# Four row blocks loaded into free adjacency columns, with the second pair's copies, first packing and the last pair's work reordered

**Trace summary.** How to read it: one execution, slowest core, us unless ns; L and a number is a source line. 1 busy time by engine, 2 the same in 40 slices (tenths; PEclk the granted TensorE clock), 3 DMA queues, 4 the chain that set the end, 5 groups by cost and what they waited for, 6 DMA issues and landing times. The chain is left out here.

```text
span 919.7 us, 13530 instructions
## 1 busy us (share of the span) xinstructions
PE 875.9 (95%) x5104; PEld 539.4 (59%) x5104; DVE 571.2 (62%) x1548; ACT 451.4 (49%) x605; POOL 120.4 (13%) x246
## 2 busy tenths in 40 slices
PE   1979999998999999999999999999999999999995
PEld 1858888885445455455545554586455555675553
DVE  5556877668976575866766787676334342461557
ACT  2476565656897776958868788653100000000000
POOL 0001001011100120230132012122100000010112
PEclk9989999999999999999999999999999999999999
DMA  9869766600100000010100000000000000000012
GB/s 314 328 221 408 285 224 227 157 2 12 35 13 1 1 13 0 1 12 1 12 1 0 7 1 1 4 1 1 1 1 1 1 1 1 1 1 1 24 46 80
DMA packets 21066, 56.09 MB, mean 61 GB/s; under 512 B 7693, under 2 KB 16523, under 8 KB 17931
## 3 DMA queue, kind: packets, MB, share of 16 engines
q1 hardware_dynamic: 21002, 55.24, 18.0%
HBM read 51.81 MB, written 3.42 MB: 60 GB/s over the span
## 5 line engine op out<-in xcount | busy, mean ns | idle before, releaser
L752 PE MATMUL sum<-adj_t,xs 128*128 128x256 fp8e4 (+1 forms) x1688 | 231.0, 295 | 1.6 <-ACT zt L493 1.6
L855 PE MATMUL sum<-zone,xs 128*128 128x512 f16 (+1 forms) x1092 | 232.3, 364 | 0.0
L752 PEld LDWEIGHTS sum<-adj_t,xs 128*128 128x128 f16 x1688 | 165.9, 99 | 53.1 <-ACT zt L493 1.7
L855 PEld LDWEIGHTS sum<-zone,xs 128*128 128x128 f16 x1092 | 107.0, 98 | 112.8 <-issue 1.0
L1267 DVE TENSOR_TENSOR zone<-zone 128x1024 f16<-128x1024 f32 (+1 forms) x91 | 104.2, 1146 | 98.9 <-ACT zone L507 98.9
L838 PE MATMUL sum<-adj_t,xs 128*128 128x512 fp8e4 (+1 forms) x728 | 160.3, 366 | 3.5 <-DVE xs L1077 3.5
L507 ACT ACTIVATE zone<-zone 128x1024 f16<-128x1024 f32 (+1 forms) x91 | 90.2, 991 | 104.1 <-PE sum L855 86.4
L1257 DVE SCALAR_TENSOR_TENSOR zone<-zone,columns,adj_t 128x512 f32<-128x512 f32 (+1 forms) x182 | 120.9, 705 | 0.3 <-issue 0.2
L838 PEld LDWEIGHTS sum<-adj_t,xs 128*128 128x128 f16 x728 | 71.4, 98 | 78.5 <-DVE xs L1077 3.8
L451 ACT ACTIVATE zone<-slb,columns 128x512 f32<-128x512 f32 (+1 forms) x182 | 114.5, 677 | 0.4
L365 POOL TENSOR_TENSOR little<-little 128x2 f32<-128x2 f32 x52 | 16.5, 318 | 658.8 <-DVE little L1125 405.0
(11 more groups left out here) (156 smaller groups left out, 840.2 us busy)
## 6 DMA issues: line engine op xcount, KB each, us to landing
zone<-in_adj_dram SPq DMA_DIRECT2D x23, 1663.5 KB, 8.5
out_dram<-x SPq DMA_DIRECT2D x6, 512.0 KB, 2.9
x<-in_x_dram SPq DMA_DIRECT2D x2, 1280.0 KB, 7.9
zone<-in_adj_dram SPq DMA_DIRECT2D x2, 832.0 KB, 8.9
zone<-in_adj_dram SPq DMA_DIRECT2D x2, 831.5 KB, 12.1
slb<-sl_rows SPq DMA_DIRECT2D x6, 256.0 KB, 4.4
zone<-in_adj_dram SPq DMA_DIRECT2D x1, 1455.6 KB, 8.4
x<-in_x_dram SPq DMA_DIRECT2D x1, 640.0 KB, 10.5
```

The lines of the kernel that those rows point to most:

```text
L752: ins = mm(bank[:, f, 0:width], parts[:, 2 * q + mi, part, f * P:(f + 1) * P], adj_t[:, 2 * q + mi, start:start + width], start=(is_first ...
L855: ins = mm(PA[:, f, 0:width], xs[:, 2 * q + mi, part, f * P:(f + 1) * P], wr[:, g % WRS, wpart, mi, 0:width], start=(q == 0 and mi == 0 an ...
```

**Old kernel.**

| what | value |
|---|---|
| time, median of 3 runs | 920.58 us |
| time of the profiled execution | 921.68 us |
| span of the profiled execution | 919.7 us |
| granted TensorE clock, mean | 0.992 |
| TensorE matmul busy (PE) | 875.9 us, 95% |
| VectorE busy (DVE) | 571.2 us, 62% |
| ScalarE busy (ACT) | 451.4 us, 49% |
| GpSimd busy (POOL) | 120.4 us, 13% |

**Reference program.**

```python
x = layernorm(x + L0(x, adj))   # adj @ (x @ W per head) + b
x = layernorm(x + L1(x, adj))   # exp-weighted neighbours (adj masks the weights) plus gated adj @ (x @ W_gcnb)
x = layernorm(x + L2(x, adj))   # (adj != 0) @ (x @ W + b) / column sums of adj
x = layernorm(x + L3(x, adj))   # normalised (adj + I) @ ((x @ W1.T + b1) @ W2.T + b2)
```

**Patch.** Row blocks 4 to 7 go to `spare`, which are f32 views of `adj_t` columns that the pairs 4 to 11 fill later, with semaphores of their own and no wait for transposes; each is written as 26 pieces of 128 f32 (512 bytes) per partition. Rows 8 to 11 take the four slots of `raw` after the first two pairs. One more small memset precedes the adjacency loads. In the second pair, ScalarE keeps the steps q < 4 and VectorE the rest; `cast_row(4)` comes after the last of ScalarE's copies; `pack_row(4)` and `pack_row(5)` come at q = 8 and 11; the residual, variances and shift of pair 0 move behind `unpack(2)`. `turn_codes(2)` comes ahead of the last step of the second pair instead of behind it, `turn_codes(3)` at q = 9 instead of 11, `turn_codes(4)` at q = 6 instead of 8. In the last pair, `mask(0)`, `mask(1)`, `x_low(0)` and `low(0)` come ahead of the residual, and the other `x_low` are set between its parts.

```diff
-    DIRECT = 2
+    DIRECT, LATE = 2, 4
+        adj_f = adj_t[:, :, :].bitcast(F32)
+        spare = [adj_f[:, :, (DIRECT + i) * P:(DIRECT + i + 1) * P] for i in range(4)]
...
             def row_block(k, lo=0, hi=N):
-                if k < 2 * DIRECT + 4:
-                    wait(sp, quad_done, Q * (k // 2 - 1) if k > 3 else 0)
-                else:
+                slot = (k + 2) % 4
+                if 4 <= k < 8:
+                    home, arrived = spare[k - 4], spare_loaded[k - 4]
+                    last = N - (NB - 1) * P
+                    sp.dma_start(home[:, 0:NB - 1, :], adj[k * P:(k + 1) * P, 0:N - last].rearrange("p (b m) -> p b m", b=NB - 1)
+                                 ).then_inc(arrived, 16)
+                    sp.dma_start(home[:, NB - 1, 0:last], adj[k * P:(k + 1) * P, N - last:N]).then_inc(arrived, 16)
+                    return
+                if 8 <= k < 12:
+                    sp.wait_ge(quad_done, Q * (k // 2 - 3))
+                if k >= 12:
                     sp.wait_ge(cast_done, k - 2 * DIRECT - 3)
...
+            sp.wait_ge(const_made, 5)
...
+            g.memset(adj_f[:, NB - 1, (DIRECT + 1) * P - 1:(DIRECT + 4) * P:P], 0.0).then_inc(const_made, 1)
...
             def cast_row(k):
...
+                if k < 8:
+                    a.activation(bytes_row[k % 2].rearrange("p c (h n) -> p c h n", h=2),
+                                 spare[k - 4].rearrange("p (c h) n -> p c h n", h=2), ACT.Copy).then_inc(cast_done, 1)
...
-                    if k % 2 == 1:
+                    if k % 2 == 1 if h == 0 else q < LATE:
                         keep(k)
...
-                    if h > 0 and q == 8:
-                        cast_row(2 * DIRECT)
+                cast_row(2 * DIRECT)
                 cast_row(2 * DIRECT + 1)
...
+                next_high(0)
                 high(0)
-                for q in range(0, 4):
+                for q in range(1, 4):
                     next_high(q)
...
-                if DIRECT <= h < HALVES - 1 and q == {2: 11, 3: 8}.get(h, 6):
+                if h == DIRECT - 1 and q == Q - 1:
+                    turn_codes(h + 1)
+                if DIRECT <= h < HALVES - 1 and q == {2: 9}.get(h, 6):
                     turn_codes(h + 1)
                 sum_step(sums0[h % 2], xs, q, h * NARROW, NARROW, q == 0, q == Q - 1)
-                if h == DIRECT - 1 and q == Q - 1:
-                    turn_codes(h + 1)
...
-                    if q == 5:
-                        residual0(0)
-                        variances(0, 0)
-                    if q == 7:
-                        shift_rows(0, 0)
+                    if q == 8:
+                        pack_row(2 * DIRECT)
+                    if q == 11:
+                        pack_row(2 * DIRECT + 1)
...
-                if k % 2 == 0:
+                if k % 2 == 0 if h == 0 else q >= LATE:
                     keep(k)
                 layer0_first(h, q)
-            pack_row(2 * DIRECT)
-            pack_row(2 * DIRECT + 1)
             unpack(DIRECT)
-            for h in range(DIRECT, HALVES):
-                if h == HALVES - 1:
-                    weight_bias(GROUPS[0], GROUPS[1])
+            residual0(0)
+            variances(0, 0)
+            shift_rows(0, 0)
+            for h in range(DIRECT, HALVES - 1):
                 layer0_pair(h)
+            weight_bias(GROUPS[0], GROUPS[1])
+            dots0(HALVES - 3)
+            mask(0)
             mask(1)
+            x_low(xs, 0, Q, XH)
+            low(0)
+            residual0(HALVES - 2)
+            variances(2 * HALVES - 4, 2 * HALVES - 4)
+            x_low(xs, 1, Q, XH)
+            x_low(xs, 2, Q, XH)
+            shift_rows(2 * HALVES - 4, HALVES - 2)
             dots0(HALVES - 2)
-            low(0)
-            for q in range(0, 4):
-                x_low(xs, q, Q, XH)
+            x_low(xs, 3, Q, XH)
```

More of the change, by code:

```diff
@@ L172, in four_graph_layers @@
                                                                   sem("w2_loaded"), sem("wx_loaded"))
+        spare_loaded = [sem(f"spare_loaded{i}") for i in range(4)]
         raw_loaded, half_loaded = [sem(f"raw_loaded{i}") for i in range(4)], [sem("half_loaded0"), sem("half_loaded1")]
@@ L253, in row_block @@
             def row_block(k, lo=0, hi=N):
-                if k < 2 * DIRECT + 4:
-                    wait(sp, quad_done, Q * (k // 2 - 1) if k > 3 else 0)
-                else:
+                slot = (k + 2) % 4
[9 more added lines that the diff above has]
+                if k >= 12:
                     sp.wait_ge(cast_done, k - 2 * DIRECT - 3)
-                slot = (k + 2) % 4
                 if k < NB - 1:
@@ L338, in _ @@
             g.memset(pad[:, :], 0.0).then_inc(const_made, 1)
-            pool.wait_ge(const_made, 4)
+            g.memset(adj_f[:, NB - 1, (DIRECT + 1) * P - 1:(DIRECT + 4) * P:P], 0.0).then_inc(const_made, 1)
+            pool.wait_ge(const_made, 5)
             g.affine_select(out=idf[:, :], in_=idf[:, :], compare_op=ALU.not_equal, fill=1.0, base=0,
@@ L353, in _ @@
             g.memset(cshift[:, :], SHIFT).then_inc(const_made, 1)
-            pool.wait_ge(const_made, 6)
+            pool.wait_ge(const_made, 7)
             g.tensor_copy(idb[:, :], idf[:, :]).then_inc(const_made, 1)
-            pool.wait_ge(const_made, 16)
+            pool.wait_ge(const_made, 17)
             pool.wait_ge(prep_dve, 4)
@@ L387, in _ @@
             g.tensor_scalar(idb[:, :], idb[:, :], EDGE, None, ALU.mult).then_inc(const_made, 1)
-            pool.wait_ge(const_made, 17)
+            pool.wait_ge(const_made, 18)
             g.memset(adj_t[:, :, N:NP], 0.0).then_inc(adj_padded, 1)
@@ L470, in cast_row @@
                 slot = (k + 2) % 4
-                act.wait_ge(raw_loaded[slot], 16 * (k // 4 + 1 + (k == NB - 1)))
+                if k < 8:
+                    act.wait_ge(spare_loaded[k - 4], 32)
+                else:
+                    act.wait_ge(raw_loaded[slot], 16 * (k // 4 + (k == NB - 1)))
                 if k >= 2 * DIRECT + 2:
                     act.wait_ge(packed, k - 2 * DIRECT - 1)
-                a.activation(bytes_row[k % 2], raw[:, slot, :].rearrange("p (c n) -> p c n", c=Q),
-                             ACT.Copy).then_inc(cast_done, 1)
+                if k < 8:
+                    a.activation(bytes_row[k % 2].rearrange("p c (h n) -> p c h n", h=2),
+                                 spare[k - 4].rearrange("p (c h) n -> p c h n", h=2), ACT.Copy).then_inc(cast_done, 1)
+                else:
+                    a.activation(bytes_row[k % 2], raw[:, slot, :].rearrange("p (c n) -> p c n", c=Q),
+                                 ACT.Copy).then_inc(cast_done, 1)
             def code_row(k):
@@ L697, in _ @@
             mm = nc.tensor.matmul
-            pe.wait_ge(const_made, 16)
+            pe.wait_ge(const_made, 17)
             def weights_first():
@@ L1017, in weights_start @@
                 dve.wait_ge(w_loaded, 16 * 4)
-                dve.wait_ge(const_made, 16)
+                dve.wait_ge(const_made, 17)
                 for side in range(2):
@@ L1199, in layer0_pair @@
                     unpack(h + 1)
-                if h == HALVES - 1:
-                    mask(0)
                 shift_rows(2 * h - 2, h - 1)
```

**Outcome.** The kernel now needs 1.1% less time.

| what | before | after |
|---|---|---|
| median | 920.72 us, 5 runs (920.56 to 921.17) | 910.73 us, 5 runs (909.84 to 913.37) |
| time of the profiled execution | 921.68 us | 913.37 us |
| span of the profiled execution | 919.7 us | 911.6 us |
| granted TensorE clock, mean | 0.992 | 0.996 |

The ratio is 0.9894, with a 95% interval of 0.9879 to 0.9909: about 10 us faster. The profiled execution after is the longest of its five, 2.6 us over their median, so its waits may be larger than those of the other four.

The account below looks back on a forecast made before the run. TensorE was taken to bound the kernel almost everywhere. Gains of 5.7 + 2.8 + 3.5 + 1.5 = 13.5 us, with 2 us put back, gave 920.6 - 13.5 + 2 = 909 us, range 904.5 to 914.5 us.

Parts of the forecast that it names:

- The gap at the first packed pair, 5.7 us: 46 to 60.3 us: TensorE idles 5.7 us, codes of rows 4 and 5 late through late loads and packing; to be recovered.
- The low clock behind that gap, 2.8 us: After the gap the clock is 0.82 for 15.7 us, 2.8 us of lost work; most expected back without the gap.
- The gap at layer 1, 3.5 us and 1.5 us of clock: Start of layer 1: 3.5 us waiting for x's first low part, 1.5 us at clock 0.75; should vanish.
- The 2 us put back: 2 us lost again: slower 512-byte pieces, VectorE's pair 0 residual behind first unpack, earlier code transposes waiting for rows 6 to 9.
- The loads moved into a time when the DMA stood nearly still: Loads, casts and packing come forward to where the DMA share was 0.03, from 46 to 52 us; no size of its own.
- Nothing given back in later pairs: Later pairs have the same work and keep TensorE busy, so nothing should be given back there.

Follow-up runs that it names:

- the front's change alone: The changed kernel with the last pair's order put back as before; early loads and the second pair's new order stay: 915.18 us, ratio 0.9932.

**Why the prediction was right, and which of its steps missed.**

The change made the kernel 10 us faster (920.7 to 910.7 us), where 909 us were forecast with a range of 904.5 to 914.5 us. The main cause is that TensorE, which bounds the kernel, no longer stands idle at two places: where the packed row blocks begin (5.7 us idle before, 0.7 us after), since their casts and packing now run beside the second pair's copies, and where layer 1 begins (a wait of 3.5 us that is gone). With the reorder for layer 1 alone the kernel took 914.08 us, with the rest of the change alone 915.18 us. The first place does not need the early loads: with the loads alone put back and the new order kept, TensorE was busy 17.28 of the 18 us from 40 to 58 us, as in the changed kernel (13.90 before). That kernel took 912.95 us, so the early loads may still be worth some 2 us behind that place; its interval overlaps that of the changed kernel.

- **The gap at the first packed pair, 5.7 us: right in size, half right in its reason.** From 46 to 60.3 us TensorE's idle time fell from 5.7 to 0.7 us, and the first codes were turned at 53.35 instead of 58.06 us. The prediction held the codes late because rows 4 and 5 were loaded late and because packing started late. Only the second was so: before the change these rows were cast at 47.08 and 53.02 us without a wait, while the DMA stood nearly still. In the traces the early loads did not even bring them sooner: they were cast at 41.44 and 47.95 us, and at 40.00 and 44.92 us with the loads put back.
- **The low clock behind that gap, 2.8 us: right.** The granted clock from 60.3 to 76 us went from 0.82 (a mix of 1.2 and 2.4 GHz) to 1.00. From the product of pair 0 to that of pair 1 it took 24.1 us before (43.34 to 67.44) and 15.8 us after (44.13 to 59.91): 8.3 us gained, where these two terms forecast 8.5.
- **The gap at layer 1, 3.5 us and 1.5 us of clock: right.** With the last pair's reorder alone TensorE went from layer 0 to layer 1 without a gap, and that place gave 5.4 us in the trace (5.6 us in that of the whole change). The 1.5 us of clock is not certain in each execution, see below.
- **The 2 us put back: of the right kind, and somewhat too small.** In the trace of the changed kernel, its longest execution, 4.4 us went back, 1.44 at the codes of rows 6 and 7 and 2.95 at those of rows 8 and 9; in the trace of the front's change alone, which has the same loads and turns, it was 2.2 us (1.73 and 0.44). Measured by what the two remedies below give back, it is 2.4 to 3.2 us at the medians (3.2 where the second is set against the kernel before on its own chip). Two of the three reasons that were named for this term are borne out. With rows 4 to 7 laid down in 2048-byte instead of 512-byte pieces, the kernel took 908.28 us and those waits shrank to 0.4 us. With the pieces left small and two code transposes put back two steps later in TensorE's order, it took 908.41 us; in its traced execution one of the two waits was gone, and the other, 2.34 us, was not. So the price seems to be paid where a row lands late and TensorE reaches the transposes early, and either remedy gives most of it back at the medians. The two together were not run. The third reason, VectorE's residual of pair 0 behind the first unpack, is not borne out: before packing rows 7 and 9 VectorE itself waited for ScalarE's casts (1.0 and 4.2 us), and these for the DMA.
- **The loads moved into a time when the DMA stood nearly still: half right.** The DMA share from 46 to 52 us rose from 0.03 to 1.05. But at that full share it moved 314 GB/s, against 428 GB/s from 76 to 90 us with whole rows. Row 7 was cast from 61.62 us, against 61.24 with the loads put back; in these traces the early start was spent on slow pieces.
- **Nothing given back in later pairs: right.** From pair 3's product to that of pair 11 at the last pair of layer 0 there are 112.4 us before (94.50 to 206.86) and 112.2 us after (91.68 to 203.85).

The Trainium skill's page "DMA: Bandwidth & Descriptors", section Specifications, gives 512 bytes as the smallest transfer that runs at line rate. This case does not agree: 298 GB/s with 512-byte pieces and 368 GB/s with pieces of up to 2048 bytes, both from 40 to 58 us at a DMA share above 1.0 (weights are loaded in that stretch in both, and the first whole row in the second). The measurement decides.

What stays open: how much the early loads bring by themselves (the intervals leave 0 to some 4 us, the medians differ by 2.2 us), why the two places together give some 2.6 us less than the product of their ratios, and why the changed kernel's traced execution waits 2.2 us for the transposes of rows 2 and 3 where the one before waited 0.96; other executions with early loads waited 0.9 and 1.5 us.

**What to carry to other kernels.**

Look first whether an engine waits for the transfer at all, or only reaches the data late in its own order. An earlier start of a transfer can be spent again if the transfer itself becomes slower; where the free space forces a layout, look for the one with the longest contiguous pieces. An engine that runs its program in order should reach a hand-over as late as the consumer allows: two steps of other work ahead of it were worth as much here as faster loads. When a gap of the bounding engine is closed, look at once for the next supplier on its heels.

**What the runs showed of the hardware.**

- The DMA's rate at full share went with the piece size: 298 GB/s in 512-byte pieces (40 to 58 us of the changed kernel), 386 GB/s in pieces of up to 2048 bytes (34 to 40 us with long pieces), 428 GB/s for whole rows of 13 KB (76 to 90 us of the changed kernel). Some weights were loaded in the first two stretches.
- The same idle time does not always cost clock. After 3.5 us of waiting at the start of layer 1, the clock was 0.75 for 6 us in the trace before, and 1.00 in that of the kernel with the front's change alone. After a wait of 2.95 us that ended at 80.75 us it was 1.00 in the changed kernel; with the two transposes two steps later, the stretch from 76 to 90 us around a wait of 2.34 us had 0.88. The Trainium skill's page "TensorE: Matmul & The Clock Gate", section "Part 1: The HAM clock gate", calls the number of slow matmuls at a kernel's start run-variable; here something like it is seen behind waits, in traces of different kernels.
- The time was steady only with long pieces: their four runs spread over 0.8 us, the changed kernel's five over 3.5 us, the four with the loads put back over 4.0 us, the six with later transposes over 5.1 us. What makes the others unsteady is not shown.
